# Moving the loads of the down-projection weights from the GpSimd queue to the SyncE queue in an eight-core FFN, convolution, FFN kernel

## The diff under test

Five groups of `ffn_app` are touched, those that load the weights from scratch memory. The loads of `wdb` go to the SyncE queue in place of the GpSimd queue. Those of chunks 0 and 1 of the first half are listed after the quantisation of all tiles of the group and before the transposes for the next group; the other six stay where they were in the list.

```diff
                     for ti, t in enumerate(grp):
                         emit_vchain(ti, t)
 
+                    preload = {}
+                    if not (app == 1 and (gi == 0 or DBG_QUANT_ALL)):
+                        for icg2 in (0, 1):
+                            pard2 = icg2 % 2
+                            wdclob2 = (s_dmg, pard_done[pard2]) \
+                                if pard_done[pard2] else None
+                            P.op("sync", lambda e, icg2=icg2, pard2=pard2:
+                                 e.dma_start(wdb[:, pard2, :, :],
+                                             scr_d[0, icg2]),
+                                 waits=[wdclob2, (sscrw, sscrw.n)],
+                                 inc=s_wdp[pard2], dma=True)
+                            preload[(0, icg2)] = \
+                                [(s_wdp[pard2], s_wdp[pard2].n)]
+
                     if ngen is not None:
                         for _ in ngen:
                             pass
...
-                                if app == 1 and (gi == 0 or DBG_QUANT_ALL):
+                                if (hc, icg) in preload:
+                                    loaded[icg] = preload[(hc, icg)]
+                                elif app == 1 and (gi == 0
+                                                   or DBG_QUANT_ALL):
...
                                     loaded[icg] = [(sqdve, vg)]
                                 else:
-                                    P.op("gpsimd", lambda e, hc=hc, icg=icg,
+                                    P.op("sync", lambda e, hc=hc, icg=icg,
                                          pard=pard: e.dma_start(
                                              wdb[:, pard, :, :],
                                              scr_d[hc, icg]),
```

## What the kernel has to compute

```
def _bitlinear(x, w):          # int8-like rows of x, ternary w
    return einsum('bsi,oi->bso', _act_quant(x), _weight_quant(w))

def _L0_ffn_ref(x, w_gate, w_up, w_down):      # 1024 -> 4096 -> 1024
    gate = silu(_bitlinear(x, w_gate))
    up = _bitlinear(x, w_up)
    return _bitlinear(gate * up, w_down)

x = x + 0.5 * _L0_ffn_ref(_layernorm(x), ...)
x = x + _L0_attn_ref(_layernorm(x), ...)   # w_in, two causal 256-tap convolutions, gates, w_out
x = x + 0.5 * _L0_ffn_ref(_layernorm(x), ...)
```

## Baseline

| | |
|---|---|
| time, median of 2 runs | 3664.58 us (3663.34 to 3665.82) |
| the profiled execution's own time | 3667.01 us |
| its span, slowest core | 3665.5 us (cores 3638.8 to 3665.5) |
| PE busy | 2103.2 us (57%) |
| DVE busy, ACT busy | 1031.8 us, 1050.3 us |
| PE matmuls of the down projection (L769) | 2176, 540.2 us busy, 380.3 us idle ahead of them, 187.7 of it until a DMA vqT<-vq |
| loads wdb<-scr_d | 40 of 1024 KB, median 6.4 us to landing |

### Profiler output for the unedited kernel

The page is one execution under the profiler, slowest core; times in us unless marked ns, Lnnn a source line. Parts: engine busy times, 40 slices in busy tenths (PEclk is TensorE's granted clock), DMA queues, the critical chain, the costliest instruction groups (busy, mean ns, idle before and its releaser), DMA issues.

```text
span 3665.5 us, 29523 instructions; the slowest of 8 cores (3638.8 to 3665.5 us)
## 1 busy us (share of the span) xinstructions
PE 2103.2 (57%) x8594; PEld 851.8 (23%) x8594; DVE 1031.8 (28%) x2546; ACT 1050.3 (29%) x1468; POOL 85.8 (2%) x168
## 2 busy tenths in 40 slices
PE   0002342340457959967028666666663896995996
PEld 0001111110123424423002222222221442442442
DVE  0021121122115532441023122221223553353242
ACT  3443232234343330140004232322312333134021
POOL 1000000000000000000000000000000000000000
PEclk9998676675778979979559787877876997997997
DMA  9843323315342353243930000000001226324435
GB/s 246 261 124 103 103 69 103 103 58 128 107 139 79 116 104 121 97 99 98 149 57 16 18 12 15 12 15 18 15 12 57 87 93 136 146 115 88 166 138 138
DMA packets 339402, 344.40 MB, mean 94 GB/s; under 512 B 273184, under 2 KB 275232, under 8 KB 319792
## 3 DMA queue, kind: packets, MB, share of 16 engines
q1 hardware_dynamic: 313600, 201.36, 21.5%
q0 software_dynamic: 25648, 141.15, 12.1%
HBM read 255.97 MB, written 33.55 MB: 79 GB/s over the span
## 4 chain that ended last, share of the span: by engine, by line
PE 50%; DMA 25%; ACT 8%; DVE 8%; issue 7%; SPq 2%; DVEq 0%; ACTq 0%; POOL 0%; POOLq 0%
PE ppool L650 13%; PE ppool L657 13%; PE ppool L769 10%; DMA vqT<-vq 8%; DMA wfp<-wuT 4%; PE ppool L1256 4%; DMA wfp<-wdT 4%; DMA wfp<-wgT 4%; PE ppool L1140 3%; PE ppool L1083 3%; PE ppool L1206 2%; DMA catT<-gat 2%; ACT wgup L343 2%; ACT wsg L286 1%; DVE wgup L347 1%
## 5 line engine op out<-in xcount | busy, mean ns | idle before, releaser
L650 PE MATMUL ppool<-wgup,uT 128*128 128x512 bf16 x2176 | 836.6, 384 | 467.4 <-DVE wgup L347 411.8
L657 PE MATMUL ppool<-wgup,uT 128*128 128x512 bf16 x2176 | 835.5, 384 | 0.0
L769 PE MATMUL ppool<-wdb,vqT 128*128 128x512 bf16 x2176 | 540.2, 414 | 380.3 <-DMA vqT<-vq 187.7
L665 ACT ACTIVATE silu<-ppool,col_cg 128x512 f32<-128x512 f32 x272 | 186.9, 687 | 949.7 <-PE ppool L657 948.6
L650 PEld LDWEIGHTS ppool<-wgup,uT 128*128 128x128 bf16 x2176 | 215.2, 99 | 734.9 <-issue 485.4
L769 PEld LDWEIGHTS ppool<-wdb,vqT 128*128 128x128 bf16 x2176 | 224.2, 104 | 696.4 <-issue 482.1
L675 DVE TENSOR_TENSOR vbuf<-silu,ppool 128x512 bf16<-128x512 f32 x272 | 186.9, 687 | 495.0 <-ACT silu L665 495.0
L657 PEld LDWEIGHTS ppool<-wgup,uT 128*128 128x128 bf16 x2176 | 215.0, 99 | 262.5 <-issue 11.9
L1256 PE MATMUL ppool<-woutT,catT 128*128 128x512 bf16 x512 | 148.8, 456 | 139.2 <-DMA catT<-gat 120.3
L581 ACT ACTIVATE t<-vbuf,col_f 128x512 f32<-128x512 bf16 x272 | 181.5, 714 | 128.0 <-DVE dumv L77 69.3
L336 ACT ACTIVATE wsg<-wfp,hn,swv 128x2048 bf16<-128x2048 f32 x48 | 100.4, 2091 | 374.2 <-DMA wfp<-wdT 144.7
(11 more groups left out here) (114 smaller groups left out, 1275.1 us busy)
## 6 DMA issues: line engine op xcount, KB each, us to landing
wgup<-scr_g POOLq DMA_DIRECT2D x40, 1024.0 KB, 5.2
wgup<-scr_u POOLq DMA_DIRECT2D x40, 1024.0 KB, 7.4
wdb<-scr_d POOLq DMA_DIRECT2D x40, 1024.0 KB, 6.4
wfp<-wgT SPq DMA_DIRECT2D x32, 1024.0 KB, 7.2
wfp<-wuT SPq DMA_DIRECT2D x32, 1024.0 KB, 6.4
wfp<-wdT SPq DMA_DIRECT2D x32, 1024.0 KB, 6.3
scr_g<-wgup SPq DMA_DIRECT2D x16, 512.0 KB, 3.4
scr_u<-wgup SPq DMA_DIRECT2D x16, 512.0 KB, 3.4
```

The costliest lines, as they stand in the source:

```text
L650: e.matmul(ppool[:, 2 * pp, :], uT[:, ti, icc, :], wgup[:, par, 0, icc, :], start=(icc == 0), stop=(icc == 7)),
L657: e.matmul(ppool[:, 2 * pp + 1, :], uT[:, ti, icc, :], wgup[:, par, 1, icc, :], start=(icc == 0), stop=(icc == 7)),
L665: e.activation(silub[:, sp_, :], ppool[:, 2 * pp, :], AF.Silu, scale=cols["cg"][:, t:t + 1]),
L769: e.matmul(ppool[:, ti, :], vqT[:, ti, icg * 8 + icc, :], wdb[:, pard, icc, :], start=st, stop=sp2, skip_group_check=True),
```

## Measured

Change in run time: +2.8%.

The changed kernel takes 3778.64 us (median of 11 runs) against 3667.25 us for the kernel before (10 runs on the same chips): a ratio of 1.0282, 95% interval 1.0241 to 1.0324, so 2.8% slower, 103 us by the ratio. The medians include some disturbed runs of both kernels; the ratio leaves them out. In the profiled executions the slowest core's span went from 3665.5 to 3773.4 us, 107.9 us more.

The account below looks back on a forecast made before the run. Where the change acts, twelve transposes into vqT, issued by SyncE over 52.45 us, were taken to set the pace. Group losses of 2 x 22 + 2 x 30 + 18 = 122 us gave 3786 us, range 3755 to 3815.

Parts of the forecast that it names:

- a longer wait for chunk 2 of the weights: Down projection: chunk 2's load, issued behind six transposes into uT, adds about 3 us a group of six tiles.
- Nine blocks of eight matmuls move behind the last transpose: Down projection, group of six tiles: 9 of 48 blocks lose their overlap with the vqT transposes, costing 15.6 us.
- Waiting for the preload: After a group's last vqT transpose: TensorE waits for the loads of chunks 0 and 1, about 3.5 us.
- In the second FFN the loads of the second half stand behind the output stores: Between the halves: the next load is issued only after the last tile's store, costing about 8 us a group.
- 22 us for a group of the first FFN, 30 for one of the second, 18 for the last, 122 together: Five changed groups: added time of 2 x 22 + 2 x 30 + 18 = 122 us, the last having four tiles.
- The way to no loss: Quantisation: vqT transposes leave SyncE early, weights land during them, 9 blocks still overlap; near 3665 us; within 2% chance 0.05.

## Afterwards

### Why the prediction was right, and where its terms were off

The prediction said 3786 us (3755 to 3815), slower by 122 us, mainly for one reason: two loads of the down-projection weights would be issued only when SyncE had issued twelve transposes, so that TensorE would lose the time in which it used to work between them. The time came to 3778.64 us, 2.8% slower, by that mechanism. The time lies nearer to the forecast than the added time does: 122 us were forecast, and the ratio gives 103, the profiled spans 108. One smaller term of the sum, a longer wait for chunk 2 of the weights, did not come; the half clock after a stall was not in it at all.

The main cause, stated outright: **SyncE works its list in turn, and the first two weight loads of each group stand on it behind the quantisation's twelve (in the last group eight) transposes, so TensorE stands idle through the whole quantisation, 65 us at a stretch, and does in one piece afterwards what it used to do in between.** With only these two loads of a group on SyncE and all others back on GpSimd the kernel still took 1.0236 of the time before, about 87 of the 103 us. With all forty loads on SyncE, but the two early ones listed ahead of the quantisation, the first load of the second half ahead of the output stores, and the transposes into uT for the next group behind the last load, it took 0.9963. So the loss came from the place in the list, not from the queue.

Point by point:

- *Nine blocks of eight matmuls move behind the last transpose, 1.73 us each, 15.6 us a group.* It held: in the first FFN's second group 96 matmuls ran after it where 24 had been left before, 22.88 us against 8.27, which is 14.6; in the other three groups of six tiles it was 16.2, 15.4 and 16.7. Both the short and the long piece start at half clock; over 1.73 us a block that cost the short ones 1.5 to 3.1 us and the long ones 1.9 to 2.7.
- *Waiting for the preload adds about 3.5 us.* It held: the matmuls after the last transpose began later, counted from the group's first transpose into vqT, by 2.1, 2.8, 3.7 and 4.2 us in the groups of six (57.4 us against 55.3 in the first of them). In the last group, where the load took 7.11 us to land, it was 5.2.
- *Chunk 2's load stands behind six transposes into uT and costs 3 us more.* This step failed: the waits ahead of chunk 2 were 1.62, 1.51, 2.45 and 1.74 us, before 1.77, 2.40, 2.60 and 3.06. In the first of them the transposes were issued by 1375.7, after 22.12 us, and the buffer came free only when TensorE had done its late blocks, at 1377.8. In the first FFN's last group no transposes into uT follow at all, so there the term had no source. In the other groups of six the danger was real, but hidden under the first fault: with the two early loads back on GpSimd and the other six of a group on SyncE the same wait was 13.93 us in the first FFN's second group. With all forty on SyncE, the early two ahead of the quantisation and the second half's first load ahead of the output stores, the kernel still took 1.0082 of the time before. It went when the transposes into uT were listed behind the loads. So 3 us were put where 0 belonged, and a repair of the main fault alone would have met a new one.
- *In the second FFN the loads of the second half stand behind the output stores, about 8 us a group.* It held: 8.39 and 8.34 us in the groups of six, 9.39 in the last. TensorE's clock fell in these stalls, which the prediction left out: the 192 matmuls after the first took 43.50 us where 24 blocks at 1.73 are 41.5, so 2.0 us more, and in the last group 128 took 30.48 us, 2.8 over 16 blocks at that pace. But the kernel before lost nearly as much in the groups of six: after its wait of 2.60 us the 288 matmuls took 64.01 us where 62.32 is the time at full clock.
- *22 us for a group of the first FFN, 30 for one of the second, 18 for the last, 122 together.* Measured from a group's first transpose into vqT to the next group's, 16.6 us for the first FFN's second group and 27.7 for the second FFN's first; 21.7 for the last group. The first two fall short mainly by the chunk 2 term, the first also by an arrival of the preload 1.4 us earlier than put and by 1.0 in the nine blocks. The last is over: 5.2 us until the matmuls can start, 9.0 for the stall, and 7.5 in the matmuls, of which three blocks are 5.2 and the rest half clock. All five groups, one of them with the convolution behind it, add up to 109 us, 13 under the sum.
- *The way to no loss, the transposes leaving SyncE early and the weights landing during them.* It did not happen: the first preload left SyncE at 1351.88, 0.2 us after the last of the twelve.

The Trainium skill, page "DMA: Bandwidth & Descriptors", section "Issuing engines are not separate DMA queues", says that DMAs started by different engines run on the same 16 DMA engines, and that issuing from several only saves the time on the sequencer. The runs agree on the transfers: 1 MB of weights landed in 5.4 us (median) through SyncE, 6.4 through GpSimd, and with a good order the whole kernel took 0.9963. What a second issuing engine was worth here is more than the time to initiate a DMA, 0.32 us on SyncE and 0.53 on GpSimd in these traces: it was a list on which no transpose had to be waited for, and without it 103 us went. There the measurement decides.

### What to carry to other kernels

Before a DMA is moved to another engine's queue, write down that engine's list around its new place, with what each entry waits for, and read when the last entry ahead of it is issued: that moment, or the one when its own buffer comes free if that is later, plus one landing, is the new arrival. A "preload" is early only by its place in the list that issues it; here one that was listed before its use came 97 us later than the load that it replaced (issued at 1351.88, before at 1254.86). And when several waits lie behind one another, mending the largest brings the next to light: a small expected gain from one fault can be a large one that another hides.

### What the runs showed of the hardware

A stall costs more than its length where TensorE's clock falls in it. The windows of the matmuls of the down projection in the changed kernel, around a stall of 8.39 us (stretch, its length, busy us and number of matmuls, the same of weight loads, granted clock, DMA share, GB/s):

```profile
3138.30:3159.20 20.90, 20.85 (x96) 9.33 (x96) 1.00 0.23 88
3159.30:3167.60 8.30, 0.00 (x0) 0.01 (x1) 0.62 0.85 266
3167.60:3171.60 4.00, 3.98 (x10) 1.47 (x11) 0.51 0.27 109
3171.60:3211.00 39.40, 39.40 (x184) 17.70 (x181) 1.00 0.22 80
```

The clock is at its full level, 2.4 GHz, ahead of the stall, falls to half, 1.2 GHz, within it, and stays there for the first 4 us of work, with 10 matmuls in them. Around a stall of 2.45 us in the same group, behind 96 matmuls in 22.66 us, nothing of this is seen:

```profile
3135.90:3138.30 2.40, 0.00 (x0) 0.00 (x0) 1.00 0.84 256
3138.30:3142.30 4.00, 3.95 (x19) 1.86 (x20) 1.00 0.50 197
```

19 matmuls started in the 4 us after it. But the length of the stall does not decide it alone. In the kernel before, a stall of 2.40 us behind 24 matmuls in 6.69 us, themselves behind 5.97 us of idle time, was followed by half clock:

```profile
1664.50:1666.90 2.40, 0.00 (x0) 0.03 (x1) 1.00 0.64 270
1666.90:1670.90 4.00, 4.00 (x11) 1.50 (x12) 0.57 0.72 262
```

So were stalls of 2.60 and 3.06 us there, and the 288 matmuls behind each of the three took 64.0 us; behind one of 1.77 us they took 62.32. With only the two early loads on SyncE, two stalls of 3.48 and 3.45 us, each behind 96 matmuls, came out differently: 64.01 us and 62.32. What decides it is not shown.

The kernel before also ran at half clock between the transposes: its blocks of eight took 3.57 us each, with 5.3 us of idle time ahead of them and a granted clock of 0.50, and all that was hidden. That is why the busy time of these matmuls fell by 32.3 us in the slower kernel: a falling busy share of an engine was no sign of gain here. The Trainium skill, page "TensorE: Matmul & The Clock Gate", section "Wait — 56ns, not 53.3ns?", gives 426.7 ns from start to start for 512 columns at the low level and 215.7 ns at the high one; these traces agree: after the stall of 8.39 us the weight loads of the matmuls at the low level start 0.42 to 0.43 us apart (3168.00, 3168.42, 3168.85), and at the high level 288 matmuls took 62.32 us, 216.4 ns each.
